# Moving the patch embedding's products to another slot and PSUM bank, and spreading the y sums, in a software-pipelined state-space stage

### What does this kernel compute?

```python
proj = jnp.einsum('bnp,dp->bnd', patches, W) + b          # patch_dim = 768, d = 128
out = jnp.concatenate([cls, proj], axis=1) + pos_emb
...
for i in range(2):
    A = -jnp.exp(A_log[i])                                # (128, 16)
    Bm, Cm = h_in @ W_B[i] + b_B[i], h_in @ W_C[i] + b_C[i]
    dt = jax.nn.softplus(h_in @ W_dt[i] + b_dt[i])
    a, u = jnp.exp(dt[..., None] * A), (dt * h_in)[..., None] * Bm[:, :, None, :]
    _, h = jax.lax.associative_scan(_combine, (a, u), axis=1)
    y = jnp.einsum('bln,bldn->bld', Cm, h) + D_skip[i] * h_in
    y = jax.nn.gelu(y, approximate=False) @ W_mix[i] + b_mix[i]
    h_in = h_in + layernorm(y) * ln_g[i] + ln_b[i]
return h_in @ W_dec + b_dec
```

### Which lines change?

- The four embedding products of a run stand together in slot 2 of TensorE's order, behind `spread_dx` of slot 2 and `spread_dt` of slot 3, and write `mm_ps` in place of `y_ps`. They take a place of their own in the order of that bank ("emb"), so they wait for its last reader and the next user (the mix product in slot 3) waits for theirs. The wait for the gelu ahead of them is gone.
- ScalarE reads them out at the start of slot 3, ahead of the decay, in place of slot 5.
- `begin_y` and the first sum move from slot 6 to slot 4, the second sum from the end of slot 6 to slot 5; the sums of slot 7 and of the next slot 1 stay.
- ScalarE's copies of image columns for the embedding move: (6: column 0, 7: 1 and 2 | next run 1: 3, 4: 4, 6: 5 and 6, 7: 7) becomes (6: 0 and 1, 7: 2 and 3 | 4: 4, 6: 5 and 6, 7: 7).
- The rest of the diff computes the places in the order of `mm_ps` from a list per run, where they were constants.

```diff
@@ -335,8 +335,10 @@
                 act.wait_ge(embedded, 2 if g == 2 else part_of(g - 1, e // (HALF_E // 2)) + 1)
                 nc.scalar.activation(xc[0:2 * ROWS, e, :], columns_of(xg[g % 2], e), ACT.Copy).then_inc(copied, 1)
 
-        def embed(pe, g, half, es):
-
+        def embed(pe, g, half, es, taken=None):
+
+            if taken is not None:
+                at_least(pe, mm_free, taken)
             first, last = (0, HALF_E) if half is None else (HALF_E // 2 * half, HALF_E // 2 * (half + 1))
             for e in es:
                 k = 2 * ROWS + 2 if e == 0 else 2 * ROWS
@@ -344,7 +346,7 @@
                     pe.wait_ge(copied_first, HALF_E * g + e + 1)
                 else:
                     pe.wait_ge(copied, HALF_E * (g - 2) + e + 1)
-                ins = pe.matmul(y_ps[:, 0:PATCHES], w_tok[0:k, e, :], xc[0:k, e, :],
+                ins = pe.matmul((y_ps if g < 2 else mm_ps)[:, 0:PATCHES], w_tok[0:k, e, :], xc[0:k, e, :],
                                 start=(e == first), stop=(e == last - 1))
             if es[-1] == last - 1:
                 ins.then_inc(embedded, 1)
@@ -362,19 +364,19 @@
                                      ACT.Copy).then_inc(emb_read, 1)
             else:
                 at_least(act, h0_made, g - 2)
-                nc.scalar.activation(h0_half[half][:, :], y_ps[:, 0:PATCHES], ACT.Copy).then_inc(emb_read, 1)
-
-        def add_halves(pool, g):
-
-            pool.wait_ge(emb_read, parts_done(g))
+                nc.scalar.activation(h0_half[half][:, :], mm_ps[:, 0:PATCHES], ACT.Copy).then_inc(mm_free, 1)
+
+        def add_halves(pool, g, taken):
+
+            pool.wait_ge(mm_free, taken + 1)
             at_least(pool, dec_mm, g - 3)
             halves = [t[:, :].rearrange("d (g p) -> d g p", g=G) for t in h0_half]
             nc.gpsimd.tensor_tensor(patches_of(h0[g % 4]), halves[0], halves[1], ALU.add).then_inc(h0_made, 1)
 
-        def begin_y(pe, l, s, g, parts):
+        def begin_y(pe, l, s, g):
 
             at_least(pe, gelu_made, s)
-            pe.wait_ge(emb_read, parts)
+            pe.wait_ge(emb_read, 2)
             pe.matmul(y_ps[:, 0:T], skip[:, l, :], hin_of(l, g), start=True, stop=False,
                       skip_group_check=True).then_inc(y_begun, 1)
 
@@ -570,39 +572,33 @@
...
 
-        COPIES = (((6, (0,)), (7, (1, 2))), ((1, (3,)), (4, (4,)), (6, (5, 6)), (7, (7,))))
+        COPIES = (((6, (0, 1)), (7, (2, 3))), ((4, (4,)), (6, (5, 6)), (7, (7,))))
 
         def copied_in(r, j):
 
@@ -617,15 +613,19 @@
 
             return PAIRS * (pre[1] if pairs is None else pre[1] - 1)
 
-        ORDER = {(None, 0): ("center", "var0", "dt", "b", "c"), (None, 1): ("dt", "b", "c"),
-                 (0, None): ("mix", "var"), (1, None): ("mix", "var", "dec"),
-                 (0, 0): ("center", "var0", "mix", "dt", "var", "b", "c"),
-                 (1, 1): ("dt", "b", "mix", "c", "var", "dec"), (None, None): ()}
-
-        def taken_in(post, pre, taken):
+        BEFORE_EMB = {(None, 0): ("center", "var0", "dt", "b", "c"), (None, 1): ("dt", "b"), (0, None): (), (1, None): (),
+                      (0, 0): ("center", "var0"), (1, 1): ("dt", "b"), (None, None): ()}
+        AFTER_EMB = {(None, 0): (), (None, 1): ("c",), (0, None): ("mix", "var"), (1, None): ("mix", "var", "dec"),
+                     (0, 0): ("mix", "dt", "var", "b", "c"), (1, 1): ("mix", "c", "var", "dec"), (None, None): ()}
+
+        def order_in(r, post, pre):
 
             kind = (None if post is None else post[0], None if pre is None else pre[0])
-            return {name: taken + i for i, name in enumerate(ORDER[kind])}
+            return BEFORE_EMB[kind] + (("emb",) if embedded_in(r) else ()) + AFTER_EMB[kind]
+
+        def taken_in(r, post, pre, taken):
+
+            return {name: taken + i for i, name in enumerate(order_in(r, post, pre))}
 
         def here(name, j, part):
 
@@ -673,13 +673,13 @@
                             spread_dt(pe, pairs[0], pairs[1], j + 1)
                     if j == PAIRS - 1 and pre is not None:
                         spread_dt(pe, pre[0], pre[1], 0)
-                    if pairs is not None and j == 6:
-                        begin_y(pe, *pairs, parts_before_y(emb))
-                        sum_two(pe, pairs[1], 0)
-                    if pairs is not None and j == 7:
-                        sum_two(pe, pairs[1], 4)
                     if post is not None and j == 1:
                         sum_two(pe, post[1], 6)
+                    if pairs is not None and j == 4:
+                        begin_y(pe, *pairs)
+                        sum_two(pe, pairs[1], 0)
+                    if pairs is not None and j in (5, 7):
+                        sum_two(pe, pairs[1], j - 3)
                     if here("center", j, pre):
                         pre0_pe_center(pe, pre[2], at["center"])
                     if here("var0", j, pre):
@@ -696,18 +696,11 @@
                         post_pe_var(pe, post[1], at["var"])
                     if here("dec", j, post):
                         post1_pe_dec(pe, post[1], post[2], at["dec"])
-                    if pairs is not None and j == 6:
-                        sum_two(pe, pairs[1], 2)
                     if r == 0 and j == 3:
                         pe.wait_ge(emb_read, 1)
                         embed(pe, 1, None, range(HALF_E))
-                    if emb is not None and j in (3, 4):
-                        if j == 3 and post is not None:
-                            pe.wait_ge(gelu_made, post[1] + 1)
-                        if r == 1 and j == 3:
-                            pe.wait_ge(emb_read, 2)
-                        first, n = HALF_E // 2 * emb[1], HALF_E // 4
-                        embed(pe, *emb, range(first + n * (j - 3), first + n * (j - 2)))
+                    if emb is not None and j == 2:
+                        embed(pe, *emb, range(HALF_E // 2 * emb[1], HALF_E // 2 * (emb[1] + 1)), at["emb"])
 
             rounds(pe, run)
 
@@ -715,18 +708,18 @@
         def _(act):
             def run(r, pairs, post, pre, taken):
                 emb = embedded_in(r)
-                at = taken_in(post, pre, taken)
+                at = taken_in(r, post, pre, taken)
                 if r == 0:
                     take_embedded(act, 0, None)
                 for j in range(PAIRS):
+                    if emb is not None and j == 3:
+                        take_embedded(act, *emb)
                     if pairs is not None and j + 1 < PAIRS:
                         decay(act, pairs[0], pairs[1], j + 1)
                     if j == PAIRS - 1 and pre is not None:
                         decay(act, pre[0], pre[1], 0)
                     if r == 0 and j == 5:
                         take_embedded(act, 1, None)
-                    if emb is not None and j == 5:
-                        take_embedded(act, *emb)
                     if here("resid", j, pairs) and pairs[0] == 0:
                         keep_hin(act, pairs[2])
                     if here("center", j, pre):
@@ -788,7 +781,7 @@
                     if here("dt_sum", j, pre):
                         pre_pool_dt(pool, *pre, pairs_before(pre, pairs), at["dt"])
                     if emb is not None and emb[1] == 1 and j == 6:
-                        add_halves(pool, emb[0])
+                        add_halves(pool, emb[0], at["emb"])
                     if here("norm", j, post):
                         post_pool_norm(pool, *post)
                 if pre is not None:
```

More of the change, by code:

```diff
@@ L571, in post1_act, with parts_of_run @@
             act.sem_inc(out_made, 1)
-        MM_POST, MM_PRE = (2, 3), (5, 3)
-        BEFORE_LOOP = MM_PRE[0] + MM_POST[0] + MM_PRE[0] + MM_PRE[1] + MM_POST[0] + MM_PRE[0]
-        PER_ROUND = sum(MM_POST) + sum(MM_PRE)
         def rounds(eng, run):
[L579 to L598, removed]
+            n, taken = ngroup, 0
+            for r in range(2 * n + 4):
+                pairs, post, pre = parts_of_run(r)
+                run(r, pairs, post, pre, taken)
+                taken += len(order_in(r, post, pre))
+        def parts_of_run(r):
+            n, i = ngroup, (r - 1) // 2
+            if r < 5:
+                return ((None, None, (0, 0, 0)), ((0, 0, 0), None, None), (None, (0, 0, 0), (0, 1, 1)),
+                        ((0, 1, 1), None, (1, 2, 0)), ((1, 2, 0), (0, 1, 1), (0, 3, 2)))[r]
+            if r > 2 * n:
+                last = (1, 2 * n - 1, n - 1)
+                return ((None, (1, 2 * n - 2, n - 2), last), (last, None, None), (None, last, None))[r - 2 * n - 1]
+            if r % 2:
+                return (0, 2 * i - 1, i), (1, 2 * i - 2, i - 2), (1, 2 * i, i - 1)
+            return (1, 2 * i, i - 1), (0, 2 * i - 1, i), (0, 2 * i + 1, i + 1) if i + 1 < n else None
         def embedded_in(r):
```

### What did one profiled run look like?

How to read it: one execution, slowest core, us unless ns; L and a number is a source line. 1 busy time by engine, 2 the same in 40 slices (tenths; PEclk the granted TensorE clock), 3 DMA queues, 4 the chain that set the end, 5 groups by cost and what they waited for, 6 DMA issues and landing times. The chain is left out here.

```text
span 4064.2 us, 81835 instructions
## 1 busy us (share of the span) xinstructions
PE 3715.9 (91%) x28641; PEld 1873.3 (46%) x28641; DVE 2818.1 (69%) x3987; ACT 2697.1 (66%) x4835; POOL 2209.8 (54%) x1604
## 2 busy tenths in 40 slices
PE   4899999999999999999999995699999999995998
PEld 2333333333333333333333331466666666665998
DVE  2688888888888888888888894244445544434666
ACT  1688878878788878788878773355555555532554
POOL 1576777767677766777767673023333333323444
PEclk8899999999999999999999996799999999967999
DMA  9554445554445554445554101111111111101332
GB/s 104 57 56 49 48 44 56 56 56 49 45 47 56 56 56 50 43 47 56 56 56 46 15 5 37 52 32 37 37 37 43 42 38 39 32 26 60 94 93 76
DMA packets 255082, 201.97 MB, mean 50 GB/s; under 512 B 47603, under 2 KB 245434, under 8 KB 254681
## 3 DMA queue, kind: packets, MB, share of 16 engines
q1 hardware_dynamic: 235368, 162.91, 33.0%
q0 software_dynamic: 12544, 28.69, 2.0%
q10 hardware_dynamic: 6768, 5.15, 0.5%
HBM read 156.29 MB, written 42.79 MB: 49 GB/s over the span
## 5 line engine op out<-in xcount | busy, mean ns | idle before, releaser
L419 POOL TENSOR_TENSOR hc<-h_ring,c_st 128x870 f32<-128x870 f32 x688 | 1289.7, 1878 | 638.0 <-DVE h_ring L411 566.7
L411 DVE TENSOR_TENSOR_SCAN h_ring<-a,dx_ps 128x870 f32<-128x870 f32 x688 | 1352.9, 1966 | 28.0 <-ACT a L396 4.5
L404 DVE TENSOR_TENSOR dx_ps<-dx_ps,b_st 128x870 f32<-128x870 f32 x688 | 727.2, 1057 | 366.9 <-PE dx_ps L304 366.7
L396 ACT ACTIVATE a<-dt_ps,a_neg 128x432 f32<-128x432 f32 x1376 | 774.6, 615 | 233.1 <-PE dt_ps L304 228.1
L304 PE MATMUL dt_ps<-dt,spread 32*128 32x435 f32 x2752 | 882.3, 609 | 14.9 <-ACT a L396 5.5
L304 PE MATMUL dx_ps<-dtx,spread 32*128 32x435 f32 x2752 | 739.3, 600 | 34.1 <-DVE h_ring L411 34.0
L1224 DVE TENSOR_REDUCE mx<-s_ps 128x4 f32<-128x580 f32 x320 | 243.8, 763 | 520.3 <-PE s_ps L1193 516.5
L304 PEld LDWEIGHTS dx_ps<-dtx,spread 32*128 32x128 f32 x2752 | 229.2, 192 | 484.6 <-issue 362.8
L304 PEld LDWEIGHTS dt_ps<-dt,spread 32*128 32x128 f32 x2752 | 308.0, 192 | 152.2 <-ACT a L396 142.9
L347 PE MATMUL y_ps<-xc,w_tok 96*128 96x429 f32 (+1 forms) x688 | 340.9, 627 | 32.2 <-DMA xc<-in_L_tok_pos_emb_dram 21.7
L1299 POOL TENSOR_TENSOR oT<-o_sb,rec 128x290 f32<-128x290 f32 x128 | 99.7, 801 | 480.3 <-ACT rec L1291 480.3
(11 more groups left out here) (290 smaller groups left out, 5703.3 us busy)
## 6 DMA issues: line engine op xcount, KB each, us to landing
xg<-in_x_dram SPq DMA_DIRECT2D x387, 143.0 KB, 7.2
xg<-in_x_dram SPq DMA_DIRECT2D x387, 137.5 KB, 14.3
rows_c<-rows SPq DMA_DIRECT2D x152, 129.0 KB
h<-outb SPq DMA_DIRECT2D x43, 217.5 KB, 15.4
hT<-h SPq DMA_DIRECT2D x32, 290.0 KB, 3.0
hW<-h SPq DMA_DIRECT2D x32, 256.0 KB, 3.3
rows<-rows_b,where_int POOLq DMA_INDIRECT x160
out_dram<-res_c,target POOLq DMA_INDIRECT x152
```

The lines of the kernel that those rows point to most:

```text
L396: nc.scalar.activation(a[r][:, k, :, 1:L], dt_ps[:, k, 0:T].rearrange("d (g l) -> d g l", g=G)[:, :, 1:L], ACT.Exp, scale=a_neg[:, l, 4 * ...
L404: nc.vector.tensor_tensor(u.rearrange("p (k t) -> p k t", k=2), dx_ps[j % 2][:, :].rearrange("p (k t) -> p k t", k=2)[:, :, 0:T], b_st[l][ ...
L411: nc.vector.tensor_tensor_scan(h[r][:, :, :].rearrange("p k t -> p (k t)"), a[r][:, :, :, :].rearrange("p k g l -> p (k g l)"), u, 0.0, AL ...
L419: nc.gpsimd.tensor_tensor(hc[j][:, :, :], h[r][:, :, :], c_st[l][:, :].rearrange("p (o t) -> p o t", o=1).broadcast_to([P, 2, T]), ALU.mul ...
```

### What were the times without the change?

| | before |
|---|---|
| median of 3 executions, us | 4075.39 (4070.67 to 4095.71) |
| the profiled execution: its time, us | 4065.93 |
| span in the profile, us | 4064.2 |
| TensorE matmul busy | 3715.9 us, 91% |
| VectorE busy | 2818.1 us, 69% |
| ScalarE busy | 2697.1 us, 66% |
| GpSimd busy | 2209.8 us, 54% |
| mean granted TensorE clock | 0.916 of full |

### What was predicted before the run?

VectorE's own 24.2 us of a 27.3 us run was the floor; gelu wait 0.7 and clock up to 1.65, less some 0.3, were taken as 1.5 us a run: 86 runs, 129 us, hence 3946 us, range 3880 to 4045.

### Did it help?

Faster: a run takes 1.3% less time than it did.

| | before | after |
|---|---|---|
| median, us | 4077.47 (4070.67 to 4095.71, 4 executions) | 4025.58 (4010.98 to 4049.55, 4 executions) |
| ratio | | 0.9874, 95% interval 0.9843 to 0.9905 |
| profiled execution: time / span, us | 4065.93 / 4064.2 | 4010.98 / 4009.2 |
| mean granted TensorE clock | 0.916 | 0.937 |

A forecast was written before the change was run, and what follows sets the result against it.

The forecast's parts named there:

- The forecast of 1.5 us a run: State-space stage: the total gain taken per run, over 86 runs 129 us, hence 3946 us.
- VectorE waits for TensorE's spread, and its own work of 24.2 us a run is the floor: State-space stage: no run shorter than VectorE's 24.2 us; at most 3 us of its idle time a run can return.
- The gelu wait should go, 0.7 us a run: TensorE, slots 2 and 3: the embedding fills the stretch where it waited for the gelu, gaining 0.7 us a run.
- ScalarE's earlier read and the tighter sum in slot 5 give back some 0.3 us: ScalarE's read ahead of the decay, and slot 5's sum waiting for GpSimd, lose some 0.3 us.
- The fuller slot 2 keeps the clock up, up to 1.65 us a run: TensorE's half clock, once in two runs, avoided in most rounds: up to 1.65 us a run more, capped by VectorE's floor.
- With the half clock left as it is, 0.5 us a run and 4030 us: Case where TensorE's half-clock stretches stay: gain about 0.5 us a run, time near 4030 us.
- The strongest way to end slower: TensorE idles elsewhere, half clock every run, embedding delays slot 3's spread: 4157 us; chance of slower by over 1% 0.06.

### Why was the prediction half right?

**The main cause of the measured outcome.** The move of the embedding is good, and the move of the sums as written takes more than half of it back. With the embedding's move alone the kernel took 3958.96 us, with both 4025.58, the kernel before 4077.47. The sums' move makes TensorE wait for GpSimd at the two sums that were not moved, 1.03 and 0.67 us a round (a round is two runs, from one `outb` to the next): at the third, at the head of slot 7, and at the fourth, in slot 1. In the changed kernel TensorE's order and its waits around slot 7 were:

```profile
803.91 1.00 PE L304 MATMUL dx_ps<-dtx,spread 32*128 32x435 f32 x4 [0.42 <-DVE h_ring L413]
804.45 1.41 PE L304 MATMUL dt_ps<-dt,spread 32*128 32x435 f32 x4
806.90 0.94 PE L388 MATMUL y_ps<-hc,gather 128*32 128x435 f32 x8 [1.03 <-POOL hc L421]
807.76 1.00 PE L564 MATMUL mm_ps<-yn,w_dec 128*128 128x435 f32 x2
...
810.15 0.63 PE L304 MATMUL dx_ps<-dtx,spread 32*128 32x435 f32 x2
```

and GpSimd's at the same time:

```profile
803.88 1.12 POOL L554 TENSOR_TENSOR yn<-yc,rstd 128x435 f32<-128x435 f32 x1 [1.58 <-ACT rstd L543]
804.94 3.83 POOL L421 TENSOR_TENSOR hc<-h_ring,c_st 128x870 f32<-128x870 f32 x2
```

The sum at 806.90 waits 1.03 us: GpSimd, which had waited 1.58 us for ScalarE's `rstd` (made from TensorE's variance product), made the normalisation product (`yn`, 1.12 us) ahead of the `hc` that the sum needs. The decode and the next spread of dt*x stand behind that sum on TensorE, and VectorE then stalls 1.49 us. With the embedding's move alone the same place looks like this:

```profile
740.91 1.13 POOL L554 TENSOR_TENSOR yn<-yc,rstd 128x435 f32<-128x435 f32 x1
742.04 1.88 POOL L421 TENSOR_TENSOR hc<-h_ring,c_st 128x870 f32<-128x870 f32 x1
743.98 0.94 PE L388 MATMUL y_ps<-hc,gather 128*32 128x435 f32 x8 [0.22 <-POOL hc L421]
```

Count from the end of VectorE's scan of pair 5 (803.86 us in the changed kernel, 741.97 here, 1154.09 in the kernel before). TensorE is ready for the third sum 2.8 us behind it in the kernel before, 2.0 in the changed one, 1.8 with the embedding's move alone; GpSimd has the `hc` ready after 2.7, 3.0 and 2.0 us. So two things meet. TensorE comes to this sum earlier than in the kernel before, but so it does with the embedding's move alone, where the wait is 0.22 us. What the sums' move adds is the late `hc`: the sums that now stand in slots 4 and 5 are ahead of the variance product on TensorE, which starts 2.3 us before the scan ends, against 4.3 with the embedding's move alone, so `rstd` and `yn` come late, just when GpSimd could start the `hc`. At the fourth sum it is the earlier arrival: TensorE is there 3.1 us behind the start of GpSimd's last two weighings, against 4.1 in the kernel before and 3.9 with the embedding's move alone, and GpSimd needs 3.7 for them.

Three runs on this point agree: with the GpSimd product moved behind the `hc` the kernel took 3965.19 us, with the third and fourth sum behind the other products of their slots 3888.11 us, with all sums in their old slots 3958.96 us. VectorE's stall behind the decode fell from 1.49 to 0.67, 0.38 and 0.46 us in them. (It was 1.23 us in the kernel before, where TensorE came late without any wait.)

**Forecast and measured, term by term.** The forecast of 1.5 us a run was about 0.5 for the order and, as the difference, 1.0 for the clock. The traces give 0.66 a run: nothing for the order and 0.66 for the clock. The nothing is a gain and a loss: with the embedding's move alone a round at full clock takes 52.12 us, 0.73 less than the 52.85 of the kernel before, and the sums' move takes that back.

**"VectorE waits for TensorE's spread, and its own work of 24.2 us a run is the floor": right, as far as tested.** The best order reached, with the two waiting sums last in their slots, had rounds of 50.97 us, 25.5 a run, and VectorE's idle time for the spread fell from 78.4 to 33.9 us in 600.

**"The gelu wait should go, 0.7 us a run": this step failed.** TensorE no longer waits for the gelu, but the mix product behind it needs the bank that the embedding now uses, and ScalarE reads that bank only after its second table load (1283 ns). The wait for that read was 1.03 us a run (22.7 us for 22 runs), the gelu's 0.73. The Trainium skill, "ScalarE: Activation LUTs", section "What ACT_TABLE_LOAD costs", gives about 1283 ns for a table load, and the traces agree (mean 1283 ns). The value put on the wait was wrong as well: with the read ahead of that load the wait vanished, and the kernel took 4061.07 us, not less; part of that is the clock, but at the same clock of 0.97 a round was no shorter either (54.6 against 54.5 us). The sum had counted every wait of TensorE as a loss; this one, the run says, VectorE does not feel.

**"ScalarE's earlier read and the tighter sum in slot 5 give back some 0.3 us": this step failed.** No wait stands at the sum in slot 5. The waits stand at the two sums that were not moved, 1.03 and 0.67 us a round. The forecast looked at the readiness of the operands of each moved product, and neither at how much earlier TensorE comes to the sums behind them nor at how much later the variance product comes. It is also why the rounds at full clock stayed at 52.85 us. VectorE's stalls ahead of pairs 4 and 7 (1.66 and 0.81 us a round) went, and as much came back ahead of pair 3, behind the embedding (1.72), of pair 2 (0.43) and behind the decode (0.26 more): 4.74 us a round before, 4.69 after.

**"The fuller slot 2 keeps the clock up, up to 1.65 us a run": right in kind, mis-sized.** The granted clock from 1000 to 1600 us rose from 0.94 to 0.98. The mean round became 1.32 us shorter, 0.66 a run, and that is all of the gain, as full-clock rounds were equal (52.85 us). That a better clock without a new order shortens the kernel was shown on the kernel before: five useless products in its gelu wait gave 4032.14 us, a ratio of 0.9869, against 0.9874 for the change, though in its trace the mean round gained only half as much. Some episodes (stretches of half clock) remained in the changed kernel, and most of them hang on the new wait in slot 7: 16 of 19 began 48 to 51 us into the round, right at its end, and with that wait removed on GpSimd none began there. The changed kernel around one of them:

```profile
646.00:647.00 1.00, 0.29 (x4) 0.16 (x8) 1.00 (x2) 1.00 (x3) 0.94 (x2) 1.00 0.00 0
647.00:648.00 1.00, 1.00 (x9) 0.21 (x2) 0.96 (x2) 0.31 (x1) 1.00 (x1) 0.66 0.00 0
...
650.00:651.00 1.00, 1.00 (x3) 0.53 (x2) 0.00 (x0) 0.00 (x0) 1.00 (x1) 0.64 0.03 8
```

TensorE is busy 0.29 of the first microsecond, waiting for the sum's operands, and the clock, full until then, is at its half level of 1.2 GHz from about 647.3 to 650.7 us. The fall came behind this wait, 50 us into the round, and not at 10 or 35 to 37 us into it, where the kernel before had its falls.

**"With the half clock left as it is, 0.5 us a run and 4030 us": near the measured time for the opposite reason.** The clock was gained and the order was not. That 4025.58 us lies near this figure, and inside the stated range, is luck.

**The strongest way to end slower**, half clock in every run and 4157 us, did not come in the changed kernel. A weaker form of it came when ScalarE's read was put ahead of the table load: nearly every round (two runs) had an episode, and two thirds of the change's gain were gone.

### What carries over to other kernels?

When products are taken out of a slot of an in-order engine, look at every wait behind that slot: the engine comes to them earlier, and an operand that used to be ready may not be. Look as well at every product behind the slot that they are moved into: it comes later, and so does what other engines make from it, which here put `yn` in the way of `hc`. Put a product that waits for another engine behind the independent products of its slot; here that alone took the changed kernel from 4025.58 to 3888.11 us, more than twice what the change itself had brought. Compare kernels round by round at equal clock before crediting an order with a gain; that separates what the whole change's order brought (nothing) from what the clock did (all).

### What did the runs show of the hardware?

In the changed kernel TensorE's clock fell at waits of only 0.67 to 1.03 us, in a stretch where the profile shows the engine busy 92% of the time. A round at 0.97 there was 1.6 us longer than one at full clock, and in the kernel before one at 0.91 was 3.8 us longer. The Trainium skill, "TensorE: Matmul & The Clock Gate", section "HAM oscillation — how this bites in real kernels", tells of a clock that falls once per tile behind a DMA wait of about 3 to 5 us; here too most falls come with a wait, but the waits are about a microsecond and are for other engines. Nor does the fall always come behind the wait: in the kernel before the clock went down at 1197.2 us, while TensorE still worked at 32-row spreads, about 0.1 us before its wait of 0.82 us for the gelu began:

```profile
1197.10:1197.30 0.20, 0.20 (x1) 0.00 (x0) 0.20 (x2) 0.20 (x1) 0.12 (x2) 0.65 0.00 0
```

The length of the wait does not decide by itself: with the embedding's move alone TensorE waited up to 1.1 us for ScalarE's read in every run and no steady round lost its clock, and in the kernel before with filler the clock fell behind a microsecond in which the engine counted as fully busy, with small products and spreads of 32 rows. What exactly decides was not settled here.

Filling waits with useless products brought 1.3% in the kernel before and nothing on top of the change (0.9914 against 0.9874, intervals that overlap), where one of the two waits at which the clock fell stayed unfilled.
